# First norm of a two-layer decoder as a four-engine pipeline, and the row maxima of the relative attention issued one tile earlier on VectorE

### What does this kernel compute?

```python
# layer 0 attention, on _layernorm(x): the first norm
xn = x * rsqrt(mean(x * x) + 1.19e-7) * norm_w
q, k, v = xn @ w_q, xn @ w_k, xn @ w_v        # then rope, causal softmax
return x + s @ w_o                            # here x is the layernorm, so the block returns it too
# layer 1 attention, on _layernorm(x)
score = einsum('bhqd,bhkd->bhqk', q, k) + einsum('bhqd,qkd->bhqk', q, pe_k)
attn = softmax(score)
ctx = einsum('bhqk,bhkd->bhqd', attn, v) + einsum('bhqk,qkd->bhqd', attn, pe_v)
return ctx @ W_out + b_out
# decoder: x = x + block(_layernorm(x)), six times
```

### What does the change do?

The first norm is written anew: statistics, root and reciprocal go by groups of four tiles; ScalarE scales each tile and copies out half of the transposed ones, VectorE copies the other half, and GpSimd updates x with a single multiply-add that uses 1 + 1/deviation as its factor. The root of the RMS norm comes from the same variance as the layernorm's, in one ScalarE instruction for both. The norm's weight no longer scales the transposed tiles but the rows of the projection weights, on GpSimd at the end of the norm; these weights are loaded at the norm's start.

In the relative attention VectorE issues the maximum of tile t+1 where it issued that of tile t, so ahead of the copy of tile t-3, and ScalarE issues the exponential of tile t where it issued that of tile t-1. TensorE's order, the buffers and the transfers stay. The diff, with the norm's old lines left out ("..."):

```diff
@@ -134,95 +134,99 @@
         return self.cst[0:rows, a:b]
 
 
-def norm_rms_transpose(k, tag):
...
+def norm_rms_transpose(k, w, loads):
+
+
+    nc, x, xT, mv, ps = k.nc, k.x, k.xT, k.mean_var, k.ps
+    G = NT // 4
     with ExitStack() as ctx:
...
+        stats = k.sb("stats0a", [P, NT, 6], ctx=ctx)
+        inv = k.sb("inv0a", [P, 2, NT], ctx=ctx)
+        shift = k.sb("shift0a", [P, 2, NT], ctx=ctx)
+        xs = k.sb("xs0a", [P, 4, D], ctx=ctx)
+        nw = k.sb("nw0a", [P, DC], ctx=ctx)
+        s_w, s_nw, s_stat, s_aggr, s_var, s_sd, s_inv, s_shift, s_xs, s_tr, s_xtA, s_xtD = (
+            k.sem("s_n0a" + n) for n in ("w", "nw", "stat", "aggr", "var", "sd", "inv", "shift", "xs", "tr", "xtA", "xtD"))
+
+        def copy_out(t):
+            return xT[:, :, t * P:(t + 1) * P], ps[:, t % 4, 0:D].rearrange("p (c q) -> p c q", c=DC)
+
         with nc.Block() as block:
             @block.sync
             def _(sp):
+                loads(sp, s_w)
                 sp.dma_start(nw[:, :], k.d["L0_attn_norm_w"].rearrange("(c p) -> p c", p=P),
...
+                             allow_slow_non_contiguous=True).then_inc(s_nw, 16)
 
             @block.vector
             def _(dve):
...
+                for g in range(G + 2):
+                    if g < G:
+                        group = slice(4 * g, 4 * g + 4)
+                        for t in range(4 * g, 4 * g + 4):
+                            nc.vector.bn_stats(stats[:, t, :], x[:, t, :]).then_inc(s_stat, 1)
+                        for t in range(4 * g, 4 * g + 4):
+                            dve.wait_ge(s_stat, t + 1)
+                            nc.vector.bn_aggr(mv[:, t, :], stats[:, t, :]).then_inc(s_aggr, 1)
+                        dve.wait_ge(s_aggr, 4 * g + 4)
+                        nc.vector.tensor_scalar(inv[:, 0, group], mv[:, group, 1], LN_EPS, None, ALU.add)
+                        nc.vector.tensor_scalar(inv[:, 1, group], mv[:, group, 1], 1.0 + RMS_EPS, RMS_EPS * LN_EPS,
+                                                ALU.mult, ALU.add).then_inc(s_var, 1)
+                    if 1 <= g <= G:
+                        group = slice(4 * g - 4, 4 * g)
+                        dve.wait_ge(s_sd, g)
+                        nc.vector.reciprocal(inv[:, :, group], inv[:, :, group]).then_inc(s_inv, 1)
+                        dve.wait_ge(s_inv, 2 * g - 1)
+                        for z in range(2):
+                            last = nc.vector.scalar_tensor_tensor(shift[:, z, group], mv[:, group, 0], -1.0, inv[:, z, group],
+                                                                  ALU.mult, ALU.mult)
+                        last.then_inc(s_shift, 1)
+                        dve.wait_ge(s_shift, g)
+                        nc.vector.tensor_scalar(inv[:, 0, group], inv[:, 0, group], 1.0, None, ALU.add).then_inc(s_inv, 1)
+                    if g >= 2:
+                        for t in (4 * g - 7, 4 * g - 5):
+                            dve.wait_ge(s_tr, t + 1)
+                            nc.vector.tensor_copy(*copy_out(t)).then_inc(s_xtD, 1)
+
+            @block.scalar
+            def _(act):
+                for g in range(G + 1):
+                    if g < G:
+                        group = slice(4 * g, 4 * g + 4)
+                        act.wait_ge(s_var, g + 1)
+                        nc.scalar.activation(inv[:, :, group], inv[:, :, group], ACT.Sqrt).then_inc(s_sd, 1)
+                        act.wait_ge(s_shift, g + 1)
+                        for t in range(4 * g, 4 * g + 4):
+                            if t >= 4:
+                                act.wait_ge(s_tr, t - 3)
+                            nc.scalar.activation(xs[:, t % 4, :], x[:, t, :], ACT.Identity, scale=inv[:, 1, t:t + 1],
+                                                 bias=shift[:, 1, t:t + 1]).then_inc(s_xs, 1)
+                    if g >= 1:
+                        for t in (4 * g - 4, 4 * g - 2):
+                            act.wait_ge(s_tr, t + 1)
+                            dst, src = copy_out(t)
+                            nc.scalar.activation(dst, src, ACT.Copy).then_inc(s_xtA, 1)
+
+            @block.gpsimd
+            def _(pool):
+                for t in range(NT):
+                    pool.wait_ge(s_inv, 2 * (t // 4) + 2)
+                    pool.wait_ge(s_xs, t + 1)
+                    nc.gpsimd.tensor_scalar(x[:, t, :], x[:, t, :], inv[:, 0, t:t + 1], shift[:, 0, t:t + 1], ALU.mult, ALU.add)
+                pool.wait_ge(s_w, 48)
+                pool.wait_ge(s_nw, 16)
+                for c in range(DC):
+                    nc.gpsimd.tensor_scalar(w[:, c, :], w[:, c, :], nw[:, c:c + 1], None, ALU.mult)
 
             @block.tensor
             def _(pe):
...
+                for t in range(NT):
+                    pe.wait_ge(s_xs, t + 1)
+                    if t >= 4:
+                        pe.wait_ge(s_xtD if t % 2 else s_xtA, (t - 4) // 2 + 1)
+                    for c in range(DC):
+                        last = nc.tensor.transpose(ps[:, t % 4, c * P:(c + 1) * P], xs[:, t % 4, c * P:(c + 1) * P], k.c("ident"))
+                    last.then_inc(s_tr, 1)
 
 
 def norm_transpose(k, tag, tiles=NT, natural=None, loads=None):
@@ -343,7 +347,7 @@
                     units.append((len(prods), rows, q, kd[:, :, :, z, :], b * kh + HG * c, 2 + 2 * z + c))
                 prods.append((D + c * P, rows, q))
         last_unit = [max(i for i, u in enumerate(units) if u[0] == n) for n in range(len(prods))]
-        def load_weights(sp):
+        def load_weights(sp, s_w=s_w):
             if rel:
                 sp.dma_start(w[:, :, :], k.d["L1_attn_W_qkv"].rearrange("(c p) n -> p c n", p=P)).then_inc(s_w, 16)
                 sp.dma_start(bv[:, :], k.d["L1_attn_b_qkv"][2 * D:3 * D].rearrange("(a n) -> a n", a=1)).then_inc(s_w, 16)
@@ -360,11 +364,11 @@
 
         if rel:
             norm_transpose(k, "1a", loads=load_weights)
+        else:
+            norm_rms_transpose(k, w, load_weights)
         with nc.Block() as block:
             @block.sync
             def _(sp):
-                if not rel:
-                    load_weights(sp)
                 for i, (n, rows, q, dst, h0, _) in enumerate(units):
 
                     sp.wait_ge(s_lo, i + 1)
@@ -377,7 +381,8 @@
 
             @block.tensor
             def _(pe):
-                pe.wait_ge(s_w, 32 if rel else 48)
+                if rel:
+                    pe.wait_ge(s_w, 32)
                 for n, (o, rows, q) in enumerate(prods):
                     if n >= 4:
 
@@ -1113,8 +1118,8 @@
             def _(act):
                 job = 0
                 for step in order:
-                    if step[0] == "row" and step[1] >= 1 or step == ("turn", TILES - 3, 0):
-                        t = step[1] - 1 if step[0] == "row" else TILES - 1
+                    if step[0] == "row":
+                        t = step[1]
                         act.wait_ge(s_max, t + 1)
                         nc.scalar.activation(prob_tile(t, 0, S), prob_tile(t, 0, S), ACT.Exp, bias=nmax[:, t % 4:t % 4 + 1],
                                              scale=-1.0).then_inc(s_exp, 1)
@@ -1208,21 +1213,25 @@
                 nc.vector.memset(prob[:, :], 0.0)
                 nc.vector.memset(ps[:, 7, :], 0.0)
                 nc.vector.memset(dev[:, :], 0.0).then_inc(s_clear, 1)
+                def maximum(t):
+                    m = t // 2
+                    dve.wait_ge(s_row, t + 1)
+                    dve.wait_ge(s_dev[m % 3], 16 * (m // 3 + 1))
+                    if t >= 4:
+                        dve.wait_ge(s_exp, t - 3)
+                    if t >= SLOTS:
+                        dve.wait_ge(s_tr, 2 * (t - SLOTS) + 2)
+                        dve.wait_ge(s_po[m % 3], 16 * (m // 3))
+                    scores = ps[:, 2 * (t % 2):2 * (t % 2) + 2, :].rearrange("p a n -> p (a n)")
+                    nc.vector.tensor_tensor_reduce(out=prob_tile(t, 0, S), in0=scores, in1=dev_tile(t), scale=-1.0, scalar=3.0e38,
+                                                   op0=ALU.add, op1=ALU.min, accum_out=nmax[:, t % 4:t % 4 + 1]).then_inc(s_max, 1)
+
                 job = 0
                 for step in order:
-                    if step[0] == "row":
-                        t = step[1]
-                        m = t // 2
-                        dve.wait_ge(s_row, t + 1)
-                        dve.wait_ge(s_dev[m % 3], 16 * (m // 3 + 1))
-                        if t >= 4:
-                            dve.wait_ge(s_exp, t - 3)
-                        if t >= SLOTS:
-                            dve.wait_ge(s_tr, 2 * (t - SLOTS) + 2)
-                            dve.wait_ge(s_po[m % 3], 16 * (m // 3))
-                        scores = ps[:, 2 * (t % 2):2 * (t % 2) + 2, :].rearrange("p a n -> p (a n)")
-                        nc.vector.tensor_tensor_reduce(out=prob_tile(t, 0, S), in0=scores, in1=dev_tile(t), scale=-1.0, scalar=3.0e38,
```

(21 more changed lines are left out.)

### What does the profiler show before the change?

How to read it: one execution, slowest core, us unless ns; L and a number is a source line. 1 busy time by engine, 2 the same in 40 slices (tenths; PEclk the granted TensorE clock), 3 DMA queues, 4 the chain that set the end, 5 groups by cost and what they waited for, 6 DMA issues and landing times. The chain is left out here.

```text
span 2096.7 us, 35092 instructions
## 1 busy us (share of the span) xinstructions
PE 1675.4 (80%) x12902; PEld 1119.8 (53%) x12902; DVE 1067.2 (51%) x2108; ACT 890.2 (42%) x1464; POOL 492.8 (24%) x717
## 2 busy tenths in 40 slices
PE   2748898865608999999348479999999999987898
PEld 1413333344506777777323257777777777755454
DVE  5547777434421111111245267777777777713554
ACT  1105666641201111111034067787778788712321
POOL 0200111100050000000333145555555555400000
PEclk9859999977558999999757589999999999966798
DMA  2261121000222222220124665867767776400111
GB/s 67 83 164 26 21 39 20 2 6 0 106 101 73 78 97 101 78 78 13 58 70 162 81 168 168 203 193 194 198 188 193 199 196 179 143 10 16 41 60 60
DMA packets 206913, 206.08 MB, mean 98 GB/s; under 512 B 19734, under 2 KB 185502, under 8 KB 206758
## 3 DMA queue, kind: packets, MB, share of 16 engines
q1 hardware_dynamic: 202279, 190.41, 33.3%
q0 software_dynamic: 4480, 13.64, 1.8%
HBM read 121.61 MB, written 82.18 MB: 97 GB/s over the span
## 5 line engine op out<-in xcount | busy, mean ns | idle before, releaser
L1224 DVE CUSTOM_DVE_ANT_0 prob<-ps,dev 128x1024 f32<-128x1024 f32 x256 | 310.7, 1214 | 27.6 <-DMA dev<-skew_u 27.6
L1119 ACT ACTIVATE prob<-prob,nmax 128x1024 f32<-128x1024 f32 x256 | 293.0, 1145 | 6.9 <-DVE nmax L1224 6.9
L1051 PE MATMUL ps<-cst,prob 128*128 128x128 f32 x2048 | 274.9, 277 | 0.1
L1051 PEld LDWEIGHTS ps<-cst,prob 128*128 128x128 f32 x2048 | 229.0, 141 | 37.0 <-issue 16.7
L1686 PE MATMUL ps<-xeT,w 128*128 128x320 f32 x896 | 244.4, 435 | 1.5 <-ACT xeT L1711 1.5
L1231 DVE COPY probT<-ps 128x512 f32<-128x512 f32 x256 | 176.2, 688 | 130.5 <-PE ps L1051 130.5
L770 ACT ACTIVATE pT<-ps 128x512 f32<-128x512 f32 (+3 forms) x384 | 166.0, 496 | 151.7 <-PE ps L730 149.3
L807 DVE TENSOR_REDUCE nmax<-ps 128x1 f32<-128x128 f32 (+7 forms) x256 | 185.0, 753 | 81.2 <-PE ps L711 80.0
L1034 PE MATMUL ps<-ks,qs 96*128 96x512 bf16 (+4 forms) x768 | 156.6, 313 | 72.5 <-DVE nmax L1224 60.8
L1686 PEld LDWEIGHTS ps<-xeT,w 128*128 128x128 f32 x896 | 171.3, 191 | 72.7 <-issue 3.1
L1126 ACT ACTIVATE probT<-ps 128x512 f32<-128x512 f32 x256 | 152.5, 596 | 97.9 <-PE ps L1051 97.7
(11 more groups left out here) (307 smaller groups left out, 2275.1 us busy)
## 6 DMA issues: line engine op xcount, KB each, us to landing
dev<-skew_u SPq DMA_DIRECT2D x128, 256.0 KB, 2.9
skew_p<-prob SPq DMA_DIRECT2D x128, 256.0 KB, 2.9
w<-in_L_ffn_w SPq DMA_DIRECT2D x24, 896.0 KB, 6.1
skew_u<-cst SPq DMA_DIRECT2D x64, 256.0 KB, 4.4
wr<-skew_p SPq DMA_DIRECT2D x128, 128.0 KB, 2.8
qs<-qd SPq DMA_DIRECT2D x96, 128.0 KB, 3.8
ks<-kd SPq DMA_DIRECT2D x48, 256.0 KB, 5.4
qd<-parts SPq DMA_DIRECT2D x48, 128.0 KB, 1.8
```

The source lines that it names most:

```text
L1051: last = nc.tensor.transpose(ps[:, ring_bank(job), kb * P:(kb + 1) * P], prob_tile(t, (4 * h + kb) * P, (4 * h + kb + 1) * P), k.c("ident"))
L1119: nc.scalar.activation(prob_tile(t, 0, S), prob_tile(t, 0, S), ACT.Exp, bias=nmax[:, t % 4:t % 4 + 1], scale=-1.0).then_inc(s_exp, 1)
L1224: nc.vector.tensor_tensor_reduce(out=prob_tile(t, 0, S), in0=scores, in1=dev_tile(t), scale=-1.0, scalar=3.0e38, op0=ALU.add, op1=ALU.min, ...
```

### What were the times without the change?

| | us |
|---|---|
| time, median of 3 (lowest to highest) | 2097.94 (2095.59 to 2098.08) |
| profiled execution, its own time | 2098.38 |
| its span in the profile | 2096.7 |
| TensorE (matmul) busy | 1675.4, 80% |
| VectorE busy | 1067.2, 51% |
| ScalarE busy | 890.2, 42% |
| GpSimd busy | 492.8, 24% |

### What was predicted before the run?

VectorE was taken to pace the first norm and TensorE to bound the relative attention. Their gains add: 2097.9 - 25 - 30 = 2043 us, range 2016 to 2072 us.

### What happened to the run time?

Run time went down by 2.2%.

| | before | changed |
|---|---|---|
| time, median (lowest to highest), us | 2097.11 (2095.59 to 2098.08) | 2050.38 (2048.14 to 2051.44) |
| ratio, 95% interval | | 0.9776 (0.9759 to 0.9793) |
| first projection matmul, us from the start | 62.43 | 35.21 |
| relative attention, first maximum to last, us | 1215.2 to 1830.6 | 1189.4 to 1779.9 |

What follows compares the result with a forecast made beforehand.

Steps and rivals of the forecast that it cites:

- The norm, forecast at 25 us: First norm, paced by VectorE: start to first projection matmul falls from 46 us to about 20 us, gaining about 25 us.
- The middle term: First norm: ScalarE's scaling of sixteen tiles, 8.3 us, with eight copies of about the same price, 12.5 us, summed as 12.
- the other three: First norm: 5 us to the first scaled tile, 2 us for GpSimd scaling the weights, 1 us of changeover.
- The attention, forecast at 30 us: Relative attention, bound by TensorE: maxima issued one tile earlier free score banks sooner, gaining 30 us.
- the rival: Relative attention: exponentials ready one tile sooner make the gain; with only maxima moved, near 2070 us; no chance given.
- the half of the weight loads' wait: Relative attention: of TensorE's 59 us weight-load wait for maxima over 256 tiles, half counted as gain, 30 us.
- The strongest way to a slower end: Relative attention: copies behind a maximum hold TensorE's three transposition banks, costing 88 us, to 2161 us; slower given 0.03.

### Why was the prediction right?

The prediction was 2043 us (2016 to 2072), from 25 us for the first norm and 30 us for the relative attention. The kernel took 2050.4 us, and before it 2097.1 us; where a trial is compared with the kernel before, that was measured anew beside it (2098.6 or 2099.7 us).

**Main cause.** Two independent gains. The new norm alone took the kernel from 2098.6 to 2074.6 us, 24.0 us. With VectorE's maxima moved as well, and nothing else, it took 2048.4 us, another 26.2 us, and the waits of TensorE for a maximum (31.6 us of matmuls and 47.3 us of weight loads in 500 us) were gone. They add up: with the norm alone the relative attention takes 614.6 us from its first maximum to its last, as before (615.4 us), and 589.2 us with the maxima moved.

**The norm, forecast at 25 us: right in size, in part by luck.** It was said to need some 20 us instead of 46: 5 us to the first scaled tile, 12 us for ScalarE's scaling and copies, 2 us for a tail on GpSimd and 1 us to change over. The trace has 19.7 us (15.53 to 35.21 us from the start of the program), but as 4.3, 14.6, 0.5 and 0.3 us. The middle term was too small by 2.6 us, since ScalarE waits for VectorE between its groups, which follow each other every 3.0 to 3.4 us, and for TensorE's transpositions at the end; the other three were too large by nearly 3 us together. GpSimd is last, as was said, but by 0.5 us only (34.88 us against 34.38 us for the last copy): its updates take 2.16 us for four tiles, and it waits 1.08 us for scaled tiles before the last four. The first projection matmul comes 27.2 us sooner. Some 3 us of this are the weight load, which had begun only after the norm (before, the norm's last copy ended at 58.8 us and the matmul came at 62.43 us; now 34.38 and 35.21 us); nearly all the rest is the shorter pipeline.

**The attention, forecast at 30 us: right in mechanism, about a quarter too large.** Here TensorE sets the time, and it takes a score bank again once VectorE has taken the maximum of the scores in it. The forecast was that the maximum which frees a score bank stood on VectorE behind a copy that itself waited for TensorE, and that issuing it a tile sooner breaks this loop. The run with only the maxima moved shows it (26.2 us), and it rules out the rival, that exponentials ready a tile sooner make the gain: with ScalarE's exponentials in their old place nothing was lost. The term mis-sized is the half of the weight loads' wait (59 us scaled to 256 tiles) that was counted as gain; 23 to 26 us came, some 40% of it. The wait of the matmuls themselves for a maximum, 39 us over 256 tiles, was the nearer ceiling, and the forecast did not use it. The forecast that some waits return elsewhere was right, and the runs name the place. With the maximum out of the way TensorE meets the end of a chain that runs once in four tiles: VectorE completes a tile of softmax weights sorted by distance, TensorE transposes it, ScalarE copies it out, and TensorE multiplies the copy with the relative values. The matmuls' wait for that copy came to 10.4 us in 500 us, and the weight loads' rose from 16.3 to 24.4 us. With a constant tile in place of the copy, so that this wait could not occur, the kernel took 2033.6 us, 16 to 19 us less than the changed kernel.

**The strongest way to a slower end.** It was said that copies standing behind a maximum would hold the ring of three banks that the transposed tiles go through, at 2161 us. On VectorE this did not happen: in the steady part no row shows a transposition of the probabilities that waits for its copies, and the one wait for the ring that the rows name is 3.9 us in 500 us, of the output product for a copy of ScalarE. The reason is in the rows: the 215 maxima of these 500 us follow no idle time of VectorE at all (0.0 us), so the scores of the next tile are there when its maximum is issued, and a copy behind it is held for no longer than the maximum runs. The mechanism itself is real, on the other engine: with only the exponentials moved, each stood in ScalarE's list ahead of a copy and waited for a maximum that was not ready, and the kernel took 2171.4 us, 96.8 us more than with the norm alone. So in the change the move of the exponentials is harmless only because the maxima moved too, and it gains nothing.

**What stays open.** Issuing VectorE's sum, which completes the tile of weights by distance, ahead of the copy beside it changed nothing (2049.4 us). The transposition of that tile needs both, the sum as its input and the copy to free its bank, so the order of the two does not matter; but for 17.0 us in 500 us of its weight loads the profile names no releaser, so this is argued from the kernel's list and only in part shown. Halving VectorE's copies gave 6 to 10 us (2042.5 us) and moved part of the wait to ScalarE's copy, so both engines hold a share of the remaining idle time; they were not changed together.

### What carries over to other kernels?

Where engines run fixed lists, look in each list for an instruction that another engine needs soon and that stands behind one which waits for that same engine; here putting it one tile sooner took 24 to 26 us off, no instruction had to be faster, and no buffer was added. Move a consumer forward only if its producer is ready by then: moved alone, the exponentials held up the copies behind them, at 96.8 us. Size a wait of TensorE between that of its matmuls and that of its weight loads (one of 12 and 29 us over the stage gave 16 to 19 us), and then look for the next wait in the same stretch, which can take much of it (one of 39 and 59 us gave only 23 to 26 us, as another wait grew). These are two cases and no rule.

### What did the runs show of the hardware?

In these rows of VectorE's steady stream the time from one start to the next is shorter than the profile's duration. In the changed kernel:

```profile
1498.94 1.21 DVE L1226 CUSTOM_DVE_ANT_0 prob<-ps,dev 128x1024 f32<-128x1024 f32 x1
...
1500.08 0.69 DVE L1240 COPY probT<-ps 128x512 f32<-128x512 f32 x1
...
1500.68 0.28 DVE L1244 TENSOR_REDUCE wr<-cst 128x4 f32<-128x128 f32 x1
```

A maximum of 1.21 us holds up the copy for 1.14 us, and the copy of 0.69 us holds up the sum for 0.60 us, so a tile costs VectorE 1.74 us and not the 1.90 us of the two durations. On GpSimd a multiply-add of 128x256 with two columns of factors took 0.54 us (2.16 us for four), but a product of 128x384 with one column 1.24 us (2.47 us for two): half as many elements again, at 2.3 times the price. What makes that difference was not tried.
